# Attention as one unrolled chain over eight batches, with projections and half of the experts between its steps

### Which function is being tuned?

```python
x = x + tanh(g_xattn[0]) * autocorrelation(layernorm(x), ctx)        # 9 best delays per channel, softmax over them
x = x + tanh(g_ffn[0])   * (layernorm(x) @ (W + lora).T + bias)
x = x + tanh(g_xattn[1]) * attention(layernorm(x), ctx, ctx)         # 32 heads of 16, 8 key/value groups, mask
x = x + tanh(g_ffn[1])   * experts(layernorm(x))                     # 64 experts of rank 16, 16 chosen per token

def experts(xf):
    scores = xf @ Wr.T
    gates = softmax(top_k(scores, 16))                               # scattered into G, zero elsewhere
    h = einsum('nd,krd->nkr', xf, A)
    return 2 * einsum('nkr,kdr->nd', h * G[:, :, None], B)
```

### What was edited?

The loops over pairs of attention become one unrolled chain of 64 steps over eight batches. In each step TensorE computes one bank of first scores for a batch to come, so that a batch's eighth bank comes four steps before its own first step. Stacks are loaded row by row (`r`, a quarter of a batch), each row when the batch two before has used it; `q_turn` and `k_turn` are held twice. The projections of pairs 0 and 1 lie in the feed-forward part, those of pairs 2 and 3 in the steps of batches 0 to 3, and the experts of batches 0 to 3 (`MIXED`) in the steps of batches 4 to 7. Expert weights are fetched and split in 17 pieces through two buffers, and their factor goes into the gates. In the autocorrelation the softmax sum is taken over the kept exponentials, a negation moves to ScalarE, some tiles are held once where they were held twice, and a fourth set of spectra is held.

```diff
-        FIRST = {2: (("c", 0), ("c", 1)), 3: (("x", 0), ("x", 1), ("k", 0)), 4: (("q", 0), ("q", 1)), 5: (("v", 1),)}
...
+        FIRST = {1: ((0, "c", 0), (0, "c", 1)), 2: ((0, "x", 0), (0, "k", 0), (0, "v", 0)),
+                 3: ((0, "x", 1), (0, "v", 1), (0, "q", 0), (0, "q", 1)),
+                 4: ((1, "c", 0), (1, "c", 1)), 5: ((1, "x", 0), (1, "k", 0), (1, "v", 0))}
+        LAST_TURN = {0: ((1, "x", 1),), 1: ((1, "v", 1),), 2: ((1, "q", 0),)}
...
+        MAX_AHEAD = 3
+        MIXED = 4
...
+        AHEAD = {0: {1: (("c", 0),), 2: (("c", 1),), 4: (("x", 0),), 5: (("k", 0),), 6: (("x", 1),)},
+                 1: {0: (("q", 0),), 2: (("q", 1),), 4: (("v", 0),), 6: (("v", 1),)}}
...
+        def max_ahead(s):
+
+            b, n = (s + MAX_AHEAD) // GROUPS + 1, (s + MAX_AHEAD) % GROUPS
+            return (b, n) if b < B else None
...
+            def keys(b, r):
+                if b >= HELD:
+                    sp.wait_ge(less_mm, GROUPS * (b - HELD) + 2 * r + 2)
+                sp.wait_ge(k_away, 16 * (b // 2) + 16)
+                for slot, part in enumerate(SLOTS[1]):
+                    sp.dma_start(kst[32 * slot:32 * slot + 32, b % HELD, r, :, :].rearrange("p e n -> p (e n)").bitcast(F32),
+                                 k_turn[b // 2 % 2].rearrange("(r p) w u n -> w u r p n", p=32)[part, b % 2, r]
+                                 ).then_inc(stacked[r % 2][b % HELD], 16)
...
+            def load(b, r):
+                if r >= 2:
+                    sp.wait_ge(stacked[r % 2][b % HELD], 192 * (b // HELD) + 96)
+                keys(b, r)
+                queries(b, r)
...
+            for b in range(B):
+
+                if 0 < b < B - 1:
+                    load(b + 1, 3)
+                if b + 2 < B:
+                    load(b + 2, 0)
+                    load(b + 2, 1)
+                if b + 1 < B:
+                    maxima(b + 1)
+                if b == 0:
+                    keys_out(2)
+                if b + 2 < B:
+                    load(b + 2, 2)
+                if b == 1:
+                    queries_out(2)
+                if b == 2:
+                    keys_out(3)
+                if b == 3:
+                    queries_out(3)
+                if b >= MIXED + 1:
+                    store(b - MIXED - 1)
...
+            fetch(0)
+            fetch(1)
             for n in range(len(staged)):
                 split(n)
...
+                if n + 2 < len(staged):
+                    fetch(n + 2)
...
-                v.tensor_tensor(vals[:, u, :, :], top16[:, u, :, 0:DELAYS],
-                                ntop[:, u, :].unsqueeze(2).broadcast_to([P, C, DELAYS]), ALU.add).then_inc(vals_sub, 1)
-                v.reduce_sum(vsum[:, u, 0, :], vals[:, u, :, :], AX).then_inc(summed, 1)
+                v.reduce_sum(vsum[:, u, 0, :], expc[:], AX).then_inc(summed, 1)
...
-            def attention(i, ahead):
-                scores_for_max(i, 1, range(MAX_FIRST))
-                for s in range(STEPS):
-                    if s in MAX_STEPS:
-                        scores_for_max(i, 1, range(MAX_FIRST + 2 * s, MAX_FIRST + 2 * s + 2))
-                    scores_less_max(i, s)
-                    if s >= 2:
-                        attend(i, s - 2)
-                    if s == MAX_TURN:
-                        turned_maxima(i, 1)
-                    if ahead and s in AHEAD:
-                        ahead_mm(i + 1, *AHEAD[s], after_maxima=2 * i + 1)
-                    if s == 11:
-                        turned_attention(i, 0)
-                    if s == 14:
-                        output_projection(i, 0)
-                attend(i, STEPS - 2)
-                attend(i, STEPS - 1)
-                if ahead:
-                    scores_for_max(i + 1, 0, (0, 1, 2))
-                else:
-                    turned_input(0, 0)
-                turned_attention(i, 1)
-                if ahead:
-                    scores_for_max(i + 1, 0, (3, 4))
-                else:
-                    pe.wait_ge(raw_split, N_SPLITS + len(staged))
-                    router_mm(0, 0)
-                output_projection(i, 1, range(C // 2))
-                if ahead:
...
-            scores_for_max(0, 0, range(MAX_BANKS))
-            turned_maxima(0, 0)
-            with pe.Fori(0, PAIRS - 1) as i:
-                attention(i, True)
-            attention(PAIRS - 1, False)
...
+            def experts_between(m, gr):
+
+                if gr == 0 and m:
+                    experts_out(m - 1, (4, 5))
+                if gr == 0:
+                    turned_input(m)
+                if gr == 1:
+                    router_mm(m)
+                    if m:
+                        experts_out(m - 1, (6, 7))
+                if gr in (3, 4):
+                    experts_in(m, 0, (2 * gr - 6, 2 * gr - 5))
+                if gr in (5, 6):
+                    experts_in(m, 1, (2 * gr - 10, 2 * gr - 9))
+                if gr == 6:
+                    turned_gated(m, 0)
+                if gr == 7:
+                    experts_out(m, range(4))
+                    turned_gated(m, 1)
+
+            for b in range(B):
+                for gr in range(GROUPS):
+                    s = GROUPS * b + gr
+                    if max_turn(s) is not None:
+                        turned_maxima(max_turn(s))
+                    scores_less_max(s)
+                    if s >= 2:
+                        attend(s - 2)
+                    if gr == 3 and b:
+                        turned_attention(b - 1)
+                    for item in ahead_items(b, gr):
+                        ahead_mm(*item)
+                    if b >= MIXED:
+                        experts_between(b - MIXED, gr)
+                    if gr in (5, 6) and b:
+                        output_projection(b - 1, (2 * gr - 10, 2 * gr - 9))
+                    if max_ahead(s):
+                        scores_for_max(*max_ahead(s))
+            attend(STEPS - 2)
+            experts_out(MIXED - 1, (4, 5))
+            attend(STEPS - 1)
+            experts_out(MIXED - 1, (6, 7))
+            turned_input(MIXED)
+            turned_attention(B - 1)
+            router_mm(MIXED)
+            for q in (0, 1):
+                experts_in(MIXED, q)
+            output_projection(B - 1, range(C))
+            turned_input(MIXED + 1)
+            for m in range(MIXED, B):
...
-            pe.wait_ge(x_new[2][1], PAIRS + 1)
-            with pe.Fori(0, PAIRS - 1) as i:
-                for u in (0, 1):
-                    experts_step(2 * i + u, u, i)
...
+                    turned_gated(m, q)
+                if m + 1 < B:
+                    router_mm(m + 1)
+                    for q in (0, 1):
+                        experts_in(m + 1, q)
+                if m + 2 < B:
+                    turned_input(m + 2)
+                experts_out(m)
```

More of the change, by code:

```diff
@@ L26 @@
 FILL = 7
-SETS = 3
+SETS = 4
 PICKS = 3 * C + 1
@@ L37 @@
 STACK = TOP_ROW + 4
+HELD = 2
+VALUES = 5
 EXPERTS, TOPK, RANK = 64, 16, 16
@@ L278, in input_bank @@
-        def input_bank(pair, item, n):
-            first = isinstance(pair, int) and pair == 0
-            return bank[:, (FIRST_BANK if first else AHEAD_BANK)[item, n], :]
+        MAX_FIRST = RING, LESS_RING[0]
+        MAX_AHEAD = 3
+        MIXED = 4
+        AHEAD = {0: {1: (("c", 0),), 2: (("c", 1),), 4: (("x", 0),), 5: (("k", 0),), 6: (("x", 1),)},
+                 1: {0: (("q", 0),), 2: (("q", 1),), 4: (("v", 0),), 6: (("v", 1),)}}
+        AHEAD_ROWS = {2: 0, 5: 1}
+        AHEAD_BANK = {("x", 0): INPUT_BANK, ("x", 1): INPUT_BANK, ("c", 0): INPUT_BANK, ("c", 1): KEY_BANK,
+                      ("q", 0): KEY_BANK, ("q", 1): INPUT_BANK, ("k", 0): KEY_BANK, ("v", 0): KEY_BANK, ("v", 1): KEY_BANK}
@@ new lines, in flamingo_kernel, with ahead_items, max_bank @@
+        FIRST_VALUES = {(0, 0): RING, (0, 1): RING, (1, 0): RING, (1, 1): AV_BANK[1]}
+        def input_bank(pair, item, n):
+            if item == "v" and pair < 2:
+                return bank[:, FIRST_VALUES[pair, n], :]
+            return bank[:, AHEAD_BANK[item, n], :]
+        def ahead_items(b, g):
+            return [(b // 2 + 2, *i) for i in AHEAD[b % 2].get(g, ())] if b < 2 * (PAIRS - 2) else []
+        def max_bank(b, n):
+            if b == 0:
+                return bank[:, MAX_FIRST[n % 2], :]
+            return bank[:, AV_BANK[1] if (b, n) == (1, 1) else RING, :]
@@ new lines, in max_ahead, with max_turn, turned_rows, moe_rows @@
+        def max_ahead(s):
+            b, n = (s + MAX_AHEAD) // GROUPS + 1, (s + MAX_AHEAD) % GROUPS
+            return (b, n) if b < B else None
+        def max_turn(s):
+            b, n = (s + MAX_AHEAD) // GROUPS, (s + MAX_AHEAD) % GROUPS
+            return b if n == 0 and b < B else None
+        def turned_rows(pair, n):
+            return xn[:, n, :] if pair < 2 else xnp[:]
+        def moe_rows(m):
+            return xn_mix if m < MIXED else xn[:, m % 2, :]
+        def moe_turned(m):
```

(291 more changed lines are left out.)

703 lines of the change are left out of this document (303 added, 400 removed).

### What does the profiler show before the change?

The page is one execution under the profiler, slowest core; times in us unless marked ns, Lnnn a source line. Parts: engine busy times, 40 slices in busy tenths (PEclk is TensorE's granted clock), DMA queues, the critical chain, the costliest instruction groups (busy, mean ns, idle before and its releaser), DMA issues.

```text
span 475.8 us, 6880 instructions
## 1 busy us (share of the span) xinstructions
PE 424.3 (89%) x2352; PEld 334.3 (70%) x2352; DVE 268.5 (56%) x818; ACT 135.2 (28%) x274; POOL 119.3 (25%) x133
## 2 busy tenths in 40 slices
PE   6679999969998679977899979998999999999996
PEld 2445545425797559965799759996897788888884
DVE  2579999996874642335623383137515655555542
ACT  3445455422432024310333105220431111111110
POOL 2645553662862255644000000000100000000000
PEclk9979999998999889998999999999999999999999
DMA  5893222100016632484103910264000000000001
GB/s 200 254 366 111 79 68 80 34 0 1 1 45 178 148 118 83 176 230 102 47 3 128 202 48 3 88 160 85 5 1 0 1 23 22 22 14 8 23 22 44
DMA packets 18966, 38.37 MB, mean 81 GB/s; under 512 B 3305, under 2 KB 7145, under 8 KB 17537
## 3 DMA queue, kind: packets, MB, share of 16 engines
q1 hardware_dynamic: 17584, 31.09, 23.2%
q0 software_dynamic: 1072, 6.95, 4.3%
q10 hardware_dynamic: 288, 0.07, 0.1%
HBM read 25.29 MB, written 8.39 MB: 71 GB/s over the span
## 4 chain that ended last, share of the span: by engine, by line
PE 55%; DVE 23%; DMA 10%; issue 5%; ACT 3%; SPq 2%; POOL 1%; DVEq 0%
PE bank L1065 51%; DMA kst<-k_turn 5%; PE bank L1075 4%; DVE mx L972 3%; DMA k_turn<-kp 2%; DVE less L767 2%; DVE delay_terms L797 2%; DVE less L752 2%; DVE wts L780 1%; DVE xT L719 1%; DVE expc L772 1%; DVE delay_terms L789 1%; DVE top L759 1%; DVE top L748 1%; ACT xT L512 1%
## 5 line engine op out<-in xcount | busy, mean ns | idle before, releaser
L1065 PEld LDWEIGHTS bank<-vx,ET 128*128 128x128 f32 x512 | 66.1, 192 | 3.9
L1065 PE MATMUL bank<-never,ident_bf 128*128 128x512 bf16 x128 | 52.1, 407 | 16.7 <-DMA kst<-k_turn 9.9
L1065 PE MATMUL bank<-vx,ET 128*128 128x119 f32 x512 | 65.8, 272 | 0.0
L655 ACT ACTIVATE ET<-bank 128x512 f32<-128x512 f32 x64 | 38.1, 597 | 65.7 <-PE bank L1065 65.7
L401 POOL TENSOR_TENSOR var_eps<-mv,eps 128x1 f32 x8 | 1.5, 190 | 215.1 <-DVE mv L715 215.1
L972 DVE TENSOR_REDUCE mx<-bank 128x4 f32<-128x512 f32 x64 | 40.7, 686 | 14.4 <-PE bank L1065 13.8
L1065 PE MATMUL bank<-MB,qst 128*128 128x512 f32 x192 | 45.7, 393 | 1.0 <-DVE qst L719 1.0
L1065 PE MATMUL bank<-MA,xT 128*128 128x512 f32 x192 | 45.7, 393 | 0.0
L1065 PEld LDWEIGHTS bank<-MB,qst 128*128 128x128 f32 x192 | 35.5, 188 | 8.4 <-DVE qst L719 1.2
L1065 PEld LDWEIGHTS bank<-MA,xT 128*128 128x128 f32 x192 | 35.5, 188 | 7.2
L1065 PE MATMUL bank<-qst,kst 100*128 100x512 f32 x64 | 38.1, 597 | 0.0
(11 more groups left out here) (139 smaller groups left out, 711.3 us busy)
## 6 DMA issues: line engine op xcount, KB each, us to landing
qst<-q_turn SPq DMA_DIRECT2D x24, 256.0 KB, 5.7
ctx_s<-in_ctx SPq DMA_DIRECT2D x16, 256.0 KB, 2.9
q_turn<-qp SPq DMA_DIRECT2D x4, 1024.0 KB, 3.9
kst<-k_turn SPq DMA_DIRECT2D x24, 128.0 KB, 5.6
X<-in_x SPq DMA_DIRECT2D x8, 256.0 KB, 3.8
spectra<-spectra SPq DMA_DIRECT2D x16, 128.0 KB, 2.4
k_turn<-kp SPq DMA_DIRECT2D x4, 512.0 KB, 2.9
raw<-in_moe_a POOLq DMA_DIRECT2D x2, 1024.0 KB, 5.9
```

The lines of the kernel that those rows point to most:

```text
L655: a.activation(ET[:, s % 4, :, :], bank[:, LESS_RING[s % 2], :], ACT.Exp, scale=DH ** -0.5).then_inc(probs, 1)
L1065: return t.matmul(o, l, r, start=start, stop=stop)
```

### What were the times without the change?

| | |
|---|---|
| median of 3 runs | 480.5 us (477.77 to 481.44) |
| profiled execution, its own time | 477.64 us |
| its span | 475.8 us |
| mean granted TensorE clock | 0.977 of 2.4 GHz |
| TensorE busy | 424.3 us (89%) |
| VectorE busy | 268.5 us (56%) |
| ScalarE busy | 135.2 us (28%) |
| GpSimd busy | 119.3 us (25%) |

### Faster or slower?

The kernel now needs 0.93% less time.

The kernel after takes 475.4 us (median, 474.24 to 478.28) against 480.5 us before; the ratio is 0.9907, 95% interval 0.988 to 0.9934. The predicted 448 us and its range from 430 us up were missed by far: the change brings some 5 us, not 32. The profiled executions took 475.4 and 477.64 us, 2.2 us apart, so the traces show about half of the gain; the granted clock has a part in the rest, as said further down.

The account below looks back on a forecast made before the run. From 127 us on TensorE was taken to bound the kernel, with about 48 us of slack from the seam between pairs; two thirds of it, 32 us, gave 480.5 - 32 = 448 us, 430 to 470 in 8 of 10 cases.

Parts of the forecast that it names:

- the granted clock: 0.93 in 157.2 to 209.2 us before the change; it may add a little to the gain.
- The direction: Whole kernel: faster by over 1% 0.87, within 1% 0.05, slower 0.08.
- The slack: TensorE's unfilled time from 127 to 345 us: about 48 us, with 9.2 us in a 52.5 us loop pass.
- busy time shows less: Caveat on the 48 us estimate for 127 to 345 us: records differ in length, and busy time gives less slack.
- The share that the change would gain, two thirds: Of the 48 us from 127 to 345 us, the change gains two thirds, 32 us.
- The seam: Between pairs: keys go out 2.91 us, return as stack 6.10 us, only then maxima's scores start; blamed for the slack.
- new in-order waits: In the new chain: single maxima bank, doubled stack transfers, experts' choice; with the unchanged start they keep the rest of 48 us.
- mixing experts into the steps fills waits: Experts of batches 0 to 3 between the last 32 steps: the moved half keeps its length but fills waits.
- The start, called even: First 108 us: the softmax sum costs VectorE one wide reduction per batch and saves three small operations; net even.
- The rival that the prediction named: Four engines in one in-order chain stall each other: 64 steps lose 0.65 us more each, 42 us, giving 490 us; slower 0.08.

### Why was the prediction wrong?

The direction was right and the size was not: 5.1 us were measured where 32 us were forecast. The main cause is that TensorE was already nearly full in the part that was rebuilt. The change moves its work and adds no speed to it: from the first addition of the feed-forward part to the end, TensorE is busy for 330.9 us before and 330.9 us after, in the same number of matmuls. It was idle for 29.8 us of 360.7 us there before, so at that busy time no order of the work could have given back 32 us; 24.3 us of idle time are left, 5.5 us less.

- **The slack was mis-sized, and this is the step that failed.** The prediction took a full stretch, 159 records (matmuls) in 20 us or 126 ns each, for the density of full work, and got 9.2 us of slack in a loop pass of 344 records and about 48 us from 127 to 345 us. Records differ in length. Two other stretches of the kernel before, both full, show it (window, us, busy us and records of TensorE first):

```profile
339.50:353.00 13.50, 13.50 (x104) 12.73 (x103) 2.31 (x6) 6.58 (x12) 0.36 (x1) 1.00 0.02 4
400.00:420.00 20.00, 20.00 (x107) 16.95 (x106) 13.17 (x50) 3.92 (x9) 1.48 (x4) 1.00 0.07 26
```

  Steps nearly alone are full at 130 ns a record, experts at 187 ns. The stretch used as a yardstick held mostly short records, above all these (of 159; what, number, busy us):

```profile
L1065 PE MATMUL bank<-vx,ET 128*128 128x119 f32 x59 | 7.8, 272 | 0.0
L1065 PE MATMUL bank<-xT,WQ 128*128 128x256 f32 x48 | 6.2, 286 | 0.0
```

  Attended values (`vx`) start 0.111 us apart and projections 256 columns wide 0.119 us apart, while those of the output projection, 512 wide, start 0.23 us apart; the stretch held none of these, and none of the maxima's scores. The loop pass was busy for 48.73 of its 52.5 us, so its slack was 3.8 us and not 9.2 us, and from 127 to 345 us TensorE was busy for 193.84 of 218 us: 24.2 us of slack and not 48. The prediction had such numbers in its rows and set them aside with "busy time shows less".
- **The share that the change would gain, two thirds, was too large as well.** Even two thirds of 24.2 us would be 16 us. TensorE's waits for transfers (stacks, and maxima put into them) did fall from 14.1 to 0.9 us, but its waits for VectorE's maxima rose from 6.9 to 10.9 us, and 3.3 us of waits for a bank that an experts' addition still reads are new.
- **The seam was read as a cost because the chain of waits runs through it.** Keys go out and come back for 9 us in that chain, but TensorE had attended values and the output projection to do meanwhile. The reload of 6.10 us at 263.40 us, which the prediction showed, held TensorE for 0.53 us:

```profile
269.54 0.39 PE L1065 MATMUL bank<-never,ident_bf 128*128 128x512 bf16 x1 [0.53 <-DMA kst<-k_turn]
```

  The three reloads held it for 4.9, 0.5 and 0.4 us. With the reload of the stacks left out of the kernel before, it took 473.75 us in place of 480.91 us: the transfers of three seams were worth 7.2 us together.
- **That new in-order waits would keep a part of the gain was right, but the largest of them was not on its list.** The prediction listed a single bank for maxima, twice the stack transfers on one queue, and the experts' choice. The single bank has 3.8 us of waits (2.5 us before), the reloads of the stacks none. The largest, 7.1 us in place of 4.4 us, stands at the head of a step in each batch, where TensorE wants to transpose maxima that VectorE has just begun. With that transposition moved behind the step's scores and attended values, the new kernel took 470.98 us, 4.4 us less.
- **That mixing experts into the steps fills waits was nearly without object.** Attention and experts are bound by the same engine. With one of three partial products left out of most of the work between the steps (128 matmuls, some 26 us of TensorE's time), the new kernel took 449.02 us, 26.4 us less: what counts in the chain is TensorE's work, and mixing doesn't reduce it. The Trainium skill, "Perfetto Trace Analysis", section "Optimization Strategy", says that interleaving regimes may help where the most-contended engine changes over time. Here it doesn't change between the two: before, TensorE was busy for 171.41 of 186.1 us in the steps of the attention and for 97.63 of 102.2 us in the expert stage. What the mixing alone gave or cost was not tried.
- **The start, called even, cost 3.0 us in the trace.** The prediction put the new softmax sum of the autocorrelation at nothing and left the rest of the first 108 us unchanged. The autocorrelation ends some 3 us later (its last weights are begun at 108.6 us, before at 105.7 us), and the feed-forward part's first addition comes at 118.1 us in place of 115.1 us. The wide softmax sum isn't the reason: with the narrow one and the old negation put back the kernel took 477.53 us, no less than 475.4 us. The reason stays open.
- **The granted clock, called a small help, goes with a large part of the small gain.** It is a mean over stretches at 2.4 and at 1.2 GHz. The kernel before had 0.971 in the median of the 17 runs with 480.91 us, the new one 0.982 in its 11 runs with 475.4 us. In both, runs at a lower clock were the longer: before, 478.05 to 481.36 us at 0.975 and 482.4 to 483.48 us at 0.961 to 0.965; after, 474.24 to 476.4 us at 0.986 and 478.28 us at 0.978. Straight lines through these runs give, as an estimate, 2.6 and 2.8 us for 0.01, so some 3 us of the 5.1 us. In the trace before, the clock was 0.93, 0.90 and 0.91 in the stretches of 140 to 160, 160 to 180 and 200 to 220 us, which hold TensorE's three longest waits for transfers from 127 us on (4.0, 3.6 and 4.9 us). With the reload left out the last of these waits was gone and 200 to 220 us stood at 1.00, but 160 to 180 us stood at 0.83 there. That the stalls of the seam cost clock besides their own length is likely and not shown.

The rival that the prediction named, 64 steps that stall in lockstep and lose 0.65 us each, did not come: the chain is idle for 10.6 us in all, 0.17 us a step.

### What carries over to other kernels?

Before a reordering is priced, subtract TensorE's busy time from the stretch that is to be rebuilt: at the same clock that idle time is the most that any order can give back, here 29.8 us of 360.7 us, and 5.5 us of it came. A density of records is a yardstick only for the same mix of shapes. A transfer that stands in the chain of waits costs what the engine at the end of it stalls for; and when one burst of work becomes one piece per step, look at the head of each step for an operation that wants a result begun just before.

### What did the runs show of the hardware that was not expected?

TensorE's modelled busy time, which was held here to say less than the number of records, was the closer guide of the two: with 128 matmuls taken out, busy time fell by 24.1 us (424.9 to 400.8) and the kernel's time by 26.4 us. The Trainium skill, "Perfetto Trace Analysis", section "Identifying the Most-Contended Engine", calls matmul busy time a poor measure of the distance from the roofline, and points to the share of peak arithmetic (MFU) and to the busy share of weight loads. In the chain of the kernel after weight loads are busy for 178.57 of 218.5 us, 82%, and matmuls for 207.90 us, 95%; the 18% that weight loads leave were not there for a better order to take: with the transposition of the maxima moved, the chain became 5.9 us shorter (212.6 us) and matmuls were busy for 207.53 us of it.
